# Down adapter rows gathered once, W_down loaded by tile, and the activation sums moved from GpSimd to VectorE

### What is the reference?

```python
# x (8, 256, 1024); F = 2752; rank 16, one adapter per batch entry, picked by an index
gate = x @ W_gate.T + 0.5 * (x @ A_gate[idx].T) @ B_gate[idx].T
up   = x @ W_up.T   + 0.5 * (x @ A_up[idx].T)   @ B_up[idx].T
act  = silu(gate) * up
x    = x + act @ W_down.T + 0.5 * (act @ A_down[idx].T) @ B_down[idx].T
out  = x + x @ weight.T + bias + scale[idx2] * (x @ A_out[idx2].T) @ B_out[idx2].T
```

### What was edited?

The selected rows of A_down are copied once into a scratch in HBM, in the order in which the products want them; `load_ad` then takes each block's columns with 8 loads in place of 32. A load of W_down brings 32 row groups of one 128-column tile, in place of 16 groups of two tiles, in 4 loads in place of 8. The order of SyncE's loads in the sevens is written out anew. `make_moves` goes from GpSimd to VectorE, behind the sums S1 to S3 of the next unit. The diff, without some declarations, the calls that GpSimd loses, and the calls in the third and last units:

```diff
@@ -256,7 +257,13 @@
 
         def first_group(t, q):
 
+            if t == FULL:
+                return FULL * NQ + q % 2
             return t // 2 * 8 + (q * 2 + t % 2 if t < FULL - 1 else q)
+
+        def batch_place(w):
+
+            return 2 * (1 - w % 2) + w // 2
 
         def c11_stage(U):
             return (U, "E11" if plain(U) else "P2")
@@ -812,6 +815,33 @@
                     eng.wait_ge(moves.sem, moves.after((pair_number(U) - 1, "T3")))
                 return keep
 
+            def make_moves(U, which=("T1", "T3", "T2", "T4")):
+
+                if not paired(U):
+                    return
+                n = pair_number(U)
+                eng.wait_ge(act1_done, U + 1)
+                eng.wait_ge(act2_done, U + 1)
+                for m in which:
+                    if leads(U) != (m == "T1"):
+                        continue
+                    if m == "T1":
+                        if n:
+                            eng.wait_ge(t_stored, 32 * n)
+                            eng.wait_ge(moves.sem, moves.after((n - 1, "T4")))
+                        out_, in0, in1 = t_move, keep, c21buf
+                    elif m == "T3":
+                        eng.wait_ge(moves.sem, moves.after((n, "T1")))
+                        out_, in0, in1 = keep, vbuf, keep
+                    elif m == "T2":
+                        eng.wait_ge(t_stored, 32 * n + 16)
+                        out_, in0, in1 = t_move, vbuf, t_move
+                    else:
+                        eng.wait_ge(moves.sem, moves.after((n, "T2")))
+                        eng.wait_ge(t4_stored, 16 * n)
+                        out_, in0, in1 = t4_move, c21buf, t_move
+                    V.tensor_tensor(out_[:, :], in0[:, :], in1[:, :], ALU.subtract).then_inc(moves.up((n, m)), 1)
+
             def add_q(U):
 
                 eng.wait_ge(p1_done, seven_half(U))
@@ -973,12 +1004,14 @@
                     sums(U + 1, (1, 2, 3))
                 else:
                     sums_half_tile(U + 1)
+                make_moves(U - 1, ("T1", "T3", "T2"))
                 add_v(U)
                 if u in SPILL_UNITS:
                     turn_x(("y", h, SPILL_UNITS.index(u)))
                 if u + 1 < FULL:
                     sums(U + 1, (4,))
                 add_c22(U)
+                make_moves(U - 1, ("T4",))
                 first_act(U)
                 if h == 0 and u in (18, 19):
                     for j in range(2):
@@ -1023,9 +1057,8 @@
                     eng.wait_ge(spilled, 4 * 16)
                 else:
                     eng.wait_ge(ws_lo.sem, ws_lo.after((b - 1, "A22", 1)))
-                dst = turned_w[:, j, :, 2 * e:2 * e + 2, :].rearrange("p c q x -> p c (q x)")
-                V.transpose(dst.rearrange("p c (g i) -> p c g i", i=Q),
-                            src[:, :].rearrange("p (g c i) -> p c g i", g=16, c=2)).then_inc(w_turned.up(item), 1)
+                V.transpose(turned_w[:, j, e, :, :].rearrange("p q x -> p (q x)"), src[:, :]
+                            ).then_inc(w_turned.up(item), 1)
 
             def sum_weights(b, name, j):
 
@@ -1087,20 +1120,11 @@
                                 ALU.subtract).then_inc(bd_lo, 1)
 
             def turn_ad(p):
-                eng.wait_ge(ad_loaded, ad_level(p))
+                eng.wait_ge(ad_loaded, 32 * NQ * (p + 1))
                 if p > 1:
                     eng.wait_ge(ad_lo, p - 1)
-                if p < LAST:
-                    V.transpose(Ad_turned[p % 2][:, :, :, :].rearrange("p c w r -> p c w r"),
-                                Ad_raw[:, :].rearrange("p (w c i) -> p c w i", w=4, c=2)).then_inc(ad_turned, 1)
-                    return
-                for w in range(4):
-                    for q in range(NQ):
-                        last = V.transpose(
-                            Ad_turned[p % 2][q * Q:(q + 1) * Q, :, w, :],
-                            Ad_raw[w * Q:(w + 1) * Q, :].rearrange("p (z i) -> p z i", i=Q)[
-                                :, q:q + 5 - q // 2 * 2:4 - q // 2 * 2, :])
-                last.then_inc(ad_turned, 1)
+                V.transpose(Ad_turned[p % 2][:, :, :, :], Ad_raw[:, :].rearrange("p (c w i) -> p c w i", c=2, w=4)
+                            ).then_inc(ad_turned, 1)
 
             def add_step(b, tp, name):
                 r, c = DEST[name]
@@ -1470,16 +1494,9 @@
                 rows = w_down.rearrange("(g i) f -> i g f", i=Q)
                 for q in range(NQ):
                     home = buf[q * Q:(q + 1) * Q, :]
-                    for c in range(2 if bb < LAST else 1):
-                        if bb < LAST:
-                            groups = slice(16 * e, 16 * e + 16)
-                            first = first_group(2 * bb + 1 + c, q) * Q
-                            dst = home.rearrange("i (g c f) -> i c g f", c=2, f=Q)[:, c]
-                        else:
-                            groups = slice(0, 32)
-                            first = FULL * P + q % 2 * Q if e else first_group(0, q) * Q
-                            dst = home.rearrange("i (g f) -> i g f", f=Q)
-                        sp.dma_start(dst, rows[:, groups, first:first + Q]).then_inc(filled, 16)
+                    first = first_group(2 * bb + 1 + e if bb < LAST else (0, FULL)[e], q) * Q
+                    sp.dma_start(home.rearrange("i (g f) -> i g f", f=Q), rows[:, :, first:first + Q]
+                                 ).then_inc(filled, 16)
 
             def load_bd(item):
                 p = item[1]
@@ -1512,21 +1529,20 @@
                     wait_turned(sp, ("D", 1, 1))
                 else:
                     sp.wait_ge(ad_turned, p)
+                if p == 0:
+                    sp.wait_ge(ad_gathered, 16 * NB)
+                for c, tile in enumerate((2 * p + 1, 2 * p + 2) if p < LAST else (0, FULL)):
+                    for q in range(NQ):
+                        first = first_group(tile, q) * Q
+                        sp.dma_start(Ad_raw[q * Q:(q + 1) * Q, :].rearrange("r (c w i) -> r c w i", c=2, w=4)[:, c],
+                                     ad_d.rearrange("w r f -> r w f")[:, :, first:first + Q]
+                                     ).then_inc(ad_loaded, 16)
+
+            def gather_ad():
                 for b in range(NB):
-                    groups = a_down[0, bass.ds(l0[b], 1), :, :].rearrange("o r (g i) -> (o r) g i", i=Q)
-                    if p == LAST:
-                        rows = Ad_raw[b * R:(b + 1) * R, 0:P + HC].rearrange("r (g i) -> r g i", i=Q)
-                        sp.dma_start(rows[:, 0:NQ, :], groups[:, 0:2 * NQ:2, :]).then_inc(ad_loaded, 16)
-                        sp.dma_start(rows[:, NQ:NQ + 2, :], groups[:, FULL * NQ:FULL * NQ + 2, :]
-                                     ).then_inc(ad_loaded, 16)
-                        continue
-                    tp, x, e = b // 4, 1 - b // 2 % 2, b % 2
-                    place = (2 * x + tp) * 2 * Q
-                    for q in range(NQ):
-                        first, second = (first_group(2 * p + 1 + c, q) for c in range(2))
-                        sp.dma_start(Ad_raw[q * Q + e * R:q * Q + (e + 1) * R, place:place + 2 * Q].rearrange(
-                            "r (c i) -> r c i", c=2), groups[:, first:second + 1:second - first, :]
-                            ).then_inc(ad_loaded, 16)
+                    sp.dma_start(ad_d[batch_place(b // 2), b % 2 * R:(b % 2 + 1) * R, :],
+                                 a_down[0, bass.ds(l0[b], 1), :, :].rearrange("o r m -> (o r) m")
+                                 ).then_inc(ad_gathered, 16)
 
             def load_moving(g):
 
@@ -1569,34 +1585,43 @@
                 sp.dma_start(last_landed[:, :], act_d[FULL, 0:HC, :]).then_inc(last_loaded, 16)
 
             def load_sevens():
-                for g, (b, tp, name) in enumerate(ALL_STEPS):
-                    n = g % len(STEPS)
-                    if 3 <= g + 2 < len(ALL_STEPS):
-                        load_moving(g + 2)
-                    if b == 0 and tp == 0 and n < 2:
-                        load_ad(n)
-                    if b < SEVENS - 1:
-                        when = (1, 5, 6, 7) if b == 0 else (1, 2, 3, 4)
-                        if 7 * tp + n in when:
-                            i = when.index(7 * tp + n)
-                            load_down(("D", 2 * b + 2 + i // 2, i % 2))
-                        if (tp, n) == (0, 6):
-                            load_ad(2 * b + 2)
-                        elif (tp, n) == (1, 2):
-                            load_ad(2 * b + 3)
-                    elif (tp, n) == (0, 3):
-                        load_down(("D", LAST, 0))
-                    elif (tp, n) == (0, 5):
-                        load_down(("D", LAST, 1))
-                    elif (tp, n) == (0, 6):
-                        load_ad(LAST)
-                    elif (tp, n) == (1, 2):
-                        load_full()
-                    elif (tp, n) == (1, 4):
```

(88 more changed lines are left out.)

### What does the profiler show before the change?

The page is one execution under the profiler, slowest core; times in us unless marked ns, Lnnn a source line. Parts: engine busy times, 40 slices in busy tenths (PEclk is TensorE's granted clock), DMA queues, the critical chain, the costliest instruction groups (busy, mean ns, idle before and its releaser), DMA issues.

```text
span 1771.4 us, 21844 instructions
## 1 busy us (share of the span) xinstructions
PE 1598.7 (90%) x6820; PEld 1293.3 (73%) x6820; DVE 1031.7 (58%) x1060; ACT 603.8 (34%) x1043; POOL 938.5 (53%) x679
## 2 busy tenths in 40 slices
PE   6989999999999999999997566989799899799998
PEld 4777777777777777777776355768577687577886
DVE  5877666666777766666665234445445346865443
ACT  3644444444454444444443202212131223431110
POOL 5566666666657666666665325546373565451110
PEclk9999999999999999999998787989899899999999
DMA  8344434424442353443237422433433342103323
GB/s 160 84 122 122 143 116 139 129 93 127 125 114 87 120 179 111 131 154 96 95 94 210 144 62 76 110 82 100 112 98 86 108 107 85 42 17 70 70 56 63
DMA packets 295416, 187.67 MB, mean 106 GB/s; under 512 B 169413, under 2 KB 257477, under 8 KB 295109
## 3 DMA queue, kind: packets, MB, share of 16 engines
q1 hardware_dynamic: 233952, 122.28, 26.7%
q10 hardware_dynamic: 61220, 63.98, 10.9%
q0 software_dynamic: 128, 0.00, 0.0%
HBM read 131.11 MB, written 55.05 MB: 105 GB/s over the span
## 4 chain that ended last, share of the span: by engine, by line
PE 62%; issue 14%; SPq 8%; DVE 7%; POOL 5%; DMA 2%; ACT 2%; DVEq 0%; POOLq 0%; ACTq 0%
PE ps L2417 62%; SPq L1527 3%; POOL W L2207 2%; POOL keep L2234 1%; DMA raw<-in_L_cond_W_down_dram 1%; SPq L602 1%; DVE s L679 1%; SPq L1482 1%; POOL t_move L2236 1%; SPq L1447 1%; DVE s L686 1%; DVE ts L776 1%; ACT W L1683 1%; DVE vbuf L826 1%; SPq L1439 0%
## 5 line engine op out<-in xcount | busy, mean ns | idle before, releaser
L2417 PE MATMUL ps<-X_T,W 128*128 128x512 f32 x1944 | 460.3, 392 | 34.2 <-DVE vbuf L826 29.1
L2417 PEld LDWEIGHTS ps<-X_T,W 128*128 128x128 f32 x1944 | 364.3, 188 | 118.8 <-DVE vbuf L826 37.1
L2417 PE MATMUL ps<-X_B,W 128*128 128x512 f32 x1728 | 417.6, 391 | 15.5 <-ACT X_B L1712 14.0
L2417 PEld LDWEIGHTS ps<-X_B,W 128*128 128x128 f32 x1728 | 325.7, 189 | 84.8 <-issue 15.5
L2294 POOL TENSOR_TENSOR moving<-landed,moving 128x1024 fp32r<-128x1024 f32 x70 | 168.1, 2410 | 255.2 <-ACT moving L1939 255.2
L2417 PE MATMUL ps<-moving,Ws_S 128*128 128x512 f32 x960 | 235.7, 408 | 65.7 <-issue 43.6
L1116 DVE TENSOR_TENSOR acc<-acc,ps 128x1024 f32<-128x1024 f32 x140 | 169.6, 1217 | 197.3 <-PE ps L2417 197.1
L2207 POOL TENSOR_TENSOR W<-s,W 128x512 fp32r<-128x512 f32 x156 | 216.3, 1388 | 104.4 <-ACT W L1683 101.5
L2417 PEld LDWEIGHTS ps<-moving,Ws_S 128*128 128x128 f32 x960 | 190.4, 199 | 109.6 <-issue 45.5
L2417 PE MATMUL ps<-moving,Ws_A 128*128 128x512 f32 x720 | 178.0, 407 | 31.9 <-issue 21.1
L1939 ACT ACTIVATE moving<-landed 128x1024 fp32r<-128x1024 f32 x70 | 73.8, 1056 | 390.2 <-DMA landed<-moves_scratch 205.9
(11 more groups left out here) (168 smaller groups left out, 1932.7 us busy)
## 6 DMA issues: line engine op xcount, KB each, us to landing
raw<-in_L_cond_W_gate_dram SPq DMA_DIRECT2D x164, 128.0 KB, 2.8
raw<-in_L_cond_W_up_dram SPq DMA_DIRECT2D x164, 128.0 KB, 2.9
landed<-moves_scratch SPq DMA_DIRECT2D x40, 512.0 KB, 4.4
moves_scratch<-t_move ACTq DMA_DIRECT2D x60, 256.0 KB, 4.0
landed<-act_scratch SPq DMA_DIRECT2D x30, 512.0 KB, 4.6
raw<-in_x_dram SPq DMA_DIRECT2D x104, 128.0 KB, 2.8
act_scratch<-c21buf ACTq DMA_DIRECT2D x42, 256.0 KB, 2.4
raw<-in_L_cond_W_down_dram SPq DMA_DIRECT2D x160, 64.0 KB, 2.5
```

The lines of the kernel that those rows point to most:

```text
L2417: return nc.tensor.matmul(dst, stationary, moving, start=start, stop=stop, skip_group_check=True)
```

### How long did it take before?

| what | value |
|---|---|
| time, median of 3 runs | 1772.45 us (1770.03 to 1773.57) |
| the profiled execution's own time, and its span | 1773.1 us, 1771.4 us |
| busy: TensorE, VectorE, GpSimd, ScalarE | 90%, 58%, 53%, 34% of the span |
| mean granted TensorE clock | 0.963 of full |
| chain that ended last: TensorE, issue, SyncE's queue, VectorE, GpSimd | 62%, 14%, 8%, 7%, 5% |
| loads of A_down rows (`load_ad`), in all | 328 of 4 KB each |
| loads of W_down for the sevens | 160 of 64 KB each |
| the four activation sums on GpSimd, mean of one | 1304, 1300, 1345, 1337 ns (20 each) |
| sums of SBUF tiles of the same size on VectorE, mean | S1 1159, S2 692, S3 713, S4 959 ns; the product for c21buf 1763 ns |

### Did it help?

New time over old: 0.9622, so faster.

The kernel takes 1704.06 us, the median of 4 runs (1703.13 to 1708.36), against 1771.91 us before, measured beside it: 0.9622 of it, with a 95% interval of 0.9603 to 0.9641. The profiled execution took 1708.36 us, its span is 1706.4 us (1771.4 before). So the change brings about 68 us where 107 were forecast.

The account below looks back on a forecast made before the run. TensorE was taken as the limit in both stages touched. From 1772 us, 95 us for lost time in the sevens (50 and 45) and 12 us for stops in the units were subtracted: 1665 us, range 1640 to 1698.

Parts of the forecast that it names:

- the time that SyncE needs to issue loads: Sevens: 32 small adapter loads take 15.81 us per block and hold up moving loads; 8 loads take about 4 us.
- The start of the down stage: 920 to 1120 us: TensorE loses 79 us; 50 come back, the rest stays because weights land late behind other transfers.
- The steady blocks: 1120 to 1400 us: TensorE loses 50 us against full-clock matmuls; nearly all, 45 us, comes back.
- lets moving loads go first: SyncE's queue in the sevens: the new order puts moving loads first; counted within the 95 us given back, no separate size.
- The prediction's own case for a slower kernel: Sevens' gaps set by landing times and slots, nothing back; moves delay v sum 1.5 us in 20 units: 1802 us; slower 0.03.
- The units: Units: TensorE waits 24.6 us in 16 stops for VectorE's v sum; half the stops go, some 12 us net.
- The relief of VectorE: Units: taking three sums of 1.3 us off GpSimd frees the up tile's turn, for which VectorE waits 48.0 us.
- the two sums that came ahead of its v sum: Every second unit: two sums moved to VectorE precede the v sum, estimated at 0.7 to 1.2 us each.
- The gather's own price: Second half's first unit: adapter rows are gathered once; the prediction gave this copy no cost.

### Why the prediction had the direction and missed the size

The prediction was 1665 us (1640 to 1698); the kernel takes 1704 us, so the time lies outside the range, and of the 107 us forecast about 68 came. Below, "the start" of the down stage is the stretch from the units' last q sum to the third adapter sum (one such sum stands in each half block), and "the steady blocks" are the seven half blocks behind it.

**The main cause of the gain is the time that SyncE needs to issue loads, as said.** The prediction read that 32 small loads of adapter rows, 15.81 us of issuing per block, held up the moving loads that TensorE waits for. The kernel before shows it (its timeline, SyncE and ScalarE): the moving load is issued as soon as the 32 small ones are, and ScalarE has stood idle for 16.80 us when it lands.

```profile
1174.27 0.43 SPq L1561 DMA_DIRECT2D landed<-moves_scratch  x1
...
1178.63 1.06 ACT L1939 ACTIVATE moving<-landed 128x1024 fp32r<-128x1024 f32 x1 [16.80 <-DMA landed<-moves_scratch]
```

With only the gathered rows changed (8 loads, issued in 3.75 us in the kernel after), the kernel took 1714.6 us, 0.9650 of the kernel before; all the changed loads without the moved sums took 0.9565, and the whole change 0.9622. So the gather alone is four fifths of what the loads bring. The loads do not land faster, at a median of 1.9 us behind their issue for 1.6 before; what fell is the issuing.

**The start of the down stage was priced well.** The prediction gave back 50 us there. It took 231.3 us before and 178.0 after, 53.3 us less (57 in a second profile). The gathered rows alone give back 36 of them; the loads of W_down by tile and the new order, which the prediction did not price apart, the rest. That the sum fits is in part luck: the order that slowed the steady blocks, told next, cost the start too, some 8 us (165.9 us with it corrected).

**The steady blocks failed: 45 us were given back, 27.3 came.** The step that failed is that nearly all the loss there was the small loads', and that the order "lets moving loads go first" at no price. A moving load waits in SyncE's queue until TensorE frees a slot, up to 15.9 us in the kernel after, and whatever stands behind it waits too. In the new order loads of W_down stand there: VectorE waited 5.54, 3.32 and 3.00 us for three of them in one block, came late with its additions, and TensorE stopped 6.17 us for those. With the gather alone, in the old order, the seven steady half blocks took 303.0 us, with the whole change 310.3. With two of the four W_down loads of a block moved ahead of the moving loads that they stood behind, and nothing else changed, they took 294.2 us and the kernel 1678.7 us, 0.9465 of the kernel before. So of the 17.7 us that were missing in these blocks, 16.1 were lost to SyncE's order; neither the transfers nor the single buffer of W_down, which are the same in that run, held them. The prediction's own case for a slower kernel, gaps set by slots, was true of this part: the slots set its gaps.

**The units failed in sign: 12 us gained were forecast, and the two halves of units lost 4.6 and 2.0 us.** The relief of VectorE came as read: its wait ahead of the up tile fell from 48.0 to 4.2 us between 90 and 800 us. The step that failed is the net of that relief and the sums, and the sum in the other units, T1, was left out. Of a pair of units, the longer one had 3.05 us of that wait to win, and the two sums that came ahead of its v sum take 1.66 us (keep, mean of 20) and 0.68 us; they were put at 0.7 to 1.2 us each, so that together they stand at the upper end of the estimate and leave almost nothing: TensorE's stop there goes from 1.50 to 1.30 us, and the unit from 21.75 to 21.54. The shorter unit had only 0.42 us to win and got T1, 1.56 us in the mean of 20: it had no stop for the v sum before, has one now, shown in the last section, and takes 20.75 us for 19.95. With the sums put back on GpSimd and the loads as changed, a pair takes 41.69 us in place of 42.29, the two halves of units are 3.0 and 1.9 us shorter, and the kernel takes 1699.8 us, 0.9565 of the kernel before. The other 1.5 us of the first half stay open.

**The gather's own price was missing: 7.4 us.** The prediction named the copy, made once, and gave it no price. It is issued in 5.28 us straight ahead of the gate tile that VectorE needs next; VectorE waited 8.52 us for that tile (2.3 before), TensorE then stopped several times, and the granted clock fell to 0.65 of full between 530 and 540 us. From the last q sum of the first half of units to the first of the second the kernel took 94.6 us, and 87.1 before; with the gather alone added to the kernel before it took 95.1. With the gather issued behind a later load, where SyncE waits for a free buffer anyway, that stretch took 86.2 us, and the kernel 1698.1 us, 0.9551 of the kernel before.

Together, against the forecast: 18 us in the steady blocks, 19 in the units, 7 at the gather, 2 in the tail, less 3 gained at the start, which is the 42 us between 107 and the 65 of the two spans. The three corrections were each run alone, not together.

### What carries over to other kernels?

Fewer, larger loads help when one engine issues everything, since that engine paid about half a microsecond per load here, at 4 KB as at 16 KB; but ask of each load that is left what it stands behind in the queue, and keep loads that another engine will need soon ahead of those that wait for TensorE. A copy that is made once is free only where the next load in its queue has slack: moved there, this one cost nothing that the stretch shows. An operation moved to a less busy engine should be set, place by place, against the wait that it lands in: 2.3 us of sums against 3.05 us of wait gained little, and 1.6 against 0.42 lost.

### What was not expected of the hardware?

A VectorE sum of two SBUF tiles has two durations, 0.68 us and about 1.7 us, and the longer one comes beside GpSimd (timeline of the kernel after, two units):

```profile
840.02 0.68 DVE L689 TENSOR_TENSOR s<-TG,TU 128x512 f32<-128x512 f32 x1
840.16 1.69 POOL L2234 TENSOR_TENSOR W<-TG,W 128x512 fp32r<-128x512 f32 x1 [1.43 <-ACT W L1710]
840.62 1.78 DVE L843 TENSOR_TENSOR keep<-vbuf,keep 128x512 f32<-128x512 f32 x1
...
842.33 0.68 DVE L843 TENSOR_TENSOR t_move<-vbuf,t_move 128x512 f32<-128x512 f32 x1
...
861.70 1.69 POOL L2234 TENSOR_TENSOR W<-TG,W 128x512 fp32r<-128x512 f32 x1 [1.43 <-ACT W L1710]
862.16 1.78 DVE L843 TENSOR_TENSOR t_move<-keep,c21buf 128x512 f32<-128x512 f32 x1
...
864.59 3.02 PE L2412 MATMUL ps<-X_T,W 128*128 128x512 f32 x12 [0.47 <-DVE vbuf L856]
```

GpSimd's instruction starts while VectorE works on S3 and takes 1.69 us, where others of its size in these units take 1.29; VectorE's next sum starts 0.46 us later, while that one still runs, and ends 0.55 us after it. The pattern comes again one unit later, with T1, and there TensorE stops for the v sum. The Trainium skill (SBUF — State Buffer, section "SBUF: two separate sides") says that VectorE, with two SBUF inputs against a GpSimd instruction that reads SBUF, and GpSimd hold a shared pair of ports in turn for a whole instruction. The trace agrees: each seems to wait out the other, and of the 1.78 us only 0.55 lie behind GpSimd's end, near the 0.68 us of an undisturbed sum. That this is why the first sum is slow was not tried by a run of its own.

SyncE's price per load hardly changed from 4 to 64 KB: 15.81 us / 32 = 0.49 us at 4 KB, 3.75 us / 8 = 0.47 us at 16 KB, and 4.03 us / 8 = 0.50 us for the 64 KB loads of W_down in the kernel with the gather alone. It is not the same for every load: the eight copies of the gather, 172 KB each from HBM to HBM, cost 5.28 us / 8 = 0.66 us each.
